# Last layer: the square of m moves from ScalarE to GpSimd, and three engines' orders are adapted

## The edit

The square of m is computed by GpSimd, as the product of the copy with itself, and no longer by ScalarE from PSUM. It is GpSimd's first operation of each half, ahead of the layer normalisation of an earlier tile. ScalarE only copies m. VectorE computes the scale of the output before the sum of squares instead of behind it. TensorE's values, which overwrite m in PSUM, no longer wait for the square.

```diff
 (GpSimd)
+            def m_square(t, s):
+                full, freed = t + FULL, t + FREED
+                pool.compute_val(full)
+                pool.compute_val(freed)
+                pool.wait_ge(const_ready, 9)
+                pool.wait_ge(ss_ready[s], freed)
+                pool.wait_ge(m_raw_ready[s], full)
+                pool.tensor_tensor(square[s][:], m_raw[s][:], m_raw[s][:], ALU.mult).then_inc(sq_ready[s], 1)
+
...
             def graph(before, now, nxt):
                 for s, other, ending, summed in ((0, 1, now, before), (1, 0, nxt, now)):
+                    if nxt is not None:
+                        m_square(nxt, s)
                     if summed is not None:
                         norm_rows(ATTN_ITS + summed, other)
                     if nxt is not None:
 (TensorE)
             def graph_values(t, s):
-                pe.wait_ge(sq_ready[s], t + FULL)
                 pe.wait_ge(m_raw_ready[s], t + FULL)
                 project_rows(s, 3, xt[s], WG, g_part).then_inc(v_psum[s], 1)
 (ScalarE)
-            def m_square(t, s):
-                act.wait_ge(ss_ready[s], t + FREED)
-                act.wait_ge(m_psum[s], t + FULL)
-                act.activation(square[s][:], psum[s][:, 3, :], ACT.Square).then_inc(sq_ready[s], 1)
-
...
                     if nxt is not None:
-                        m_square(nxt, s)
                         m_copy(nxt, s)
                     if ending is not None:
                         gt1(ending, other, 0)
 (VectorE)
                         gt0(ending, other, 0)
+                    if now is not None:
+                        output_scale(now, s)
                     if nxt is not None:
                         head_squares(nxt, s)
-                    if now is not None:
-                        output_scale(now, s)
```

## The computation

```python
m = embs @ map_w.T + map_b
sem = m.reshape(b, s, h, dk).transpose(0, 2, 1, 3)            # 8 heads of 32
norm = jnp.maximum(jnp.linalg.norm(sem, axis=-1, keepdims=True), COS_EPS)
n = sem / norm
cos = jnp.einsum('bhsd,bhtd->bhst', n, n)
...
cos_adj = (cos > THRESHOLD).astype(embs.dtype)
...
p_attn = jax.nn.softmax(scores, axis=-1) * keep
adj = cos_adj * p_attn
...
x = _layernorm(x + _L3_gnn_ref(x, adj, ...), axis=-1)
```

## The kernel as it stood

| | before |
|---|---|
| time, median of 3 (range) | 2618.74 us (2618.68 to 2621.25) |
| the profiled execution: its time, its span | 2618.11 us, 2616.3 us |
| TensorE busy in the span | 2580.7 us (99%) |
| VectorE busy | 2085.3 us (80%) |
| ScalarE busy | 2062.8 us (79%) |
| GpSimd busy | 1115.1 us (43%) |
| in 2000 to 2041 us of the span, inside the graph layer: TensorE, VectorE, ScalarE, GpSimd busy | 40.69, 34.02, 34.70, 13.36 us of 41.00 |
| granted TensorE clock | 1.00 in that stretch |

### Profiler output for the unedited kernel

How to read it: one execution, slowest core, us unless ns; L and a number is a source line. 1 busy time by engine, 2 the same in 40 slices (tenths; PEclk the granted TensorE clock), 3 DMA queues, 4 the chain that set the end, 5 groups by cost and what they waited for, 6 DMA issues and landing times.

```text
span 2616.3 us, 94739 instructions
## 1 busy us (share of the span) xinstructions
PE 2580.7 (99%) x32414; PEld 2382.7 (91%) x32414; DVE 2085.3 (80%) x6063; ACT 2062.8 (79%) x7685; POOL 1115.1 (43%) x1673
## 2 busy tenths in 40 slices
PE   9999999999999999999999999999999999999998
PEld 8999999999999999989999999988888888888887
DVE  6877777787777777877777878878888888888887
ACT  6777777777777777767777777778888888888886
POOL 3454544454444445544545454523333333332332
PEclk9999999999999999999999999999999999999999
DMA  2222222222222222222221222111122112122211
GB/s 84 68 60 68 60 68 60 66 65 81 63 64 64 64 64 64 64 79 64 62 66 60 68 60 68 60 60 59 56 61 62 55 58 63 55 59 62 59 55 45
DMA packets 232608, 164.82 MB, mean 63 GB/s; under 512 B 80376, under 2 KB 232568, under 8 KB 232568
## 3 DMA queue, kind: packets, MB, share of 16 engines
q1 hardware_dynamic: 232568, 164.31, 21.5%
HBM read 97.15 MB, written 67.11 MB: 63 GB/s over the span
## 4 chain that ended last, share of the span: by engine, by line
PE 87%; ACT 7%; DVE 3%; issue 1%; SPq 0%; DMA 0%; POOL 0%; ACTq 0%; DVEq 0%; POOLq 0%
PE psum L526 50%; PE psum L559 9%; PE psum L621 7%; PE psum L597 7%; ACT probs_all L1014 6%; PE psum L727 6%; PE psum L744 3%; PE psum L721 2%; DVE neg_max L1245 2%; PE psum L762 1%; PE psum L772 1%; DVE probs_all L1255 1%; PE psum L535 1%; SPq L330 0%; ACT probs_all L921 0%
## 5 line engine op out<-in xcount | busy, mean ns | idle before, releaser
L921 ACT ACTIVATE probs_all<-probs_all,neg_max 128x128 f32<-128x128 f32 x1536 | 596.0, 389 | 2.3 <-DVE neg_max L1132 2.1
L406 POOL TENSOR_TENSOR probs_all<-probs_all,rcp 128x512 f32<-128x512 f32 x192 | 199.7, 1040 | 703.2 <-DVE rcp L1138 703.2
L1014 ACT ACTIVATE probs_all<-psum,neg_max 128x128 f32<-128x128 f32 x1024 | 359.6, 377 | 116.0 <-DVE neg_max L1245 116.0
L430 POOL TENSOR_SCALAR x_new<-y_sum,neg_mean,rstd 128x256 f32<-128x256 f32 x510 | 284.2, 565 | 157.6 <-ACT rstd L944 157.6
L1146 DVE COPY probs_t_all<-psum 128x512 f32<-128x512 f32 x192 | 132.8, 692 | 258.0 <-PE psum L559 257.4
L935 ACT ACTIVATE ot_hi<-psum 128x512 fp32r<-128x512 f32 x192 | 114.7, 597 | 269.7 <-PE psum L621 269.7
L1255 DVE SCALAR_TENSOR_TENSOR probs_all<-psum,probs_all 128x128 f32<-128x128 f32 x1024 | 253.1, 287 | 50.4 <-ACT probs_all L1014 49.0
L921 ACT ACTIVATION_READ_ACCUMULATOR probs_all<-probs_all,neg_max 128x1 f32 x1536 | 287.2, 187 | 0.0
L1132 DVE TENSOR_REDUCE neg_max<-probs_all 128x4 f32<-128x512 f32 x384 | 263.6, 687 | 13.3
L1126 DVE TENSOR_TENSOR probs_all<-psum,mask_add 128x512 f32<-128x512 f32 x384 | 261.5, 681 | 0.7 <-PE psum L597 0.7
L413 POOL TENSOR_TENSOR x_keep<-stage,bias_rows 128x512 f32<-128x512 f32 x192 | 245.2, 1277 | 3.2 <-DMA bias_rows<-in_attn_bo 1.8
(11 more groups left out here) (140 smaller groups left out, 7498.2 us busy)
## 6 DMA issues: line engine op xcount, KB each, us to landing
x_mid<-x_new SPq DMA_DIRECT2D x192, 256.0 KB, 2.1
stage<-x_mid SPq DMA_DIRECT2D x192, 256.0 KB, 2.7
stage<-in_x SPq DMA_DIRECT2D x64, 256.0 KB, 2.7
x_keep<-x_mid SPq DMA_DIRECT2D x64, 256.0 KB, 2.7
out<-x_new SPq DMA_DIRECT2D x64, 256.0 KB, 2.1
mask_words<-in_adj SPq DMA_DIRECT2D x256, 32.0 KB, 2.3
raw_w<-in_attn_w SPq DMA_DIRECT2D x2, 1024.0 KB, 6.4
raw_w<-in_gcn_w SPq DMA_DIRECT2D x1, 1024.0 KB, 6.0
```

Of the source, the lines that this page charges most:

```text
L430: last = pool.tensor_scalar(x_new[s][:, b * D:(b + 1) * D], y_sum[s][:, b * D:(b + 1) * D], neg_mean[s][:, b:b + 1], rstd[s][:, b:b + 1], ...
L921: last = act.activation(probs[s][:, b, h, :], probs[s][:, b, h, :], ACT.Exp, bias=neg_max[s][:, b * H + h:b * H + h + 1], accum_out=row_su ...
L1014: last = act.activation(probs[s][:, p, i, :], psum[s][:, 2 * p + q, b * N:(b + 1) * N], ACT.Exp, bias=neg_max[s][:, p * 4 + i:p * 4 + i + ...
```

## Measured

About level: a run takes 0.14% more time than it did.

The changed kernel takes 2623.99 us (median of 20 runs, 2621.76 to 2626.65) against 2620.22 us for the kernel before (20 runs beside it, 2618.68 to 2621.39): ratio 1.0014, 95% interval 1.0008 to 1.002. It is slower by about 3.8 us. Two disturbed executions are left out everywhere: one profiled execution of an experiment (5407 us; that kernel was profiled anew) and one of the kernel before beside the experiments (3738.73 us, mean granted clock 0.605).

A forecast was written before the change was run, and what follows sets the result against it. TensorE's queue, broken once per half by maxima, exponentials and gates, was taken to bound the last layer (13.92 us per half). ScalarE's freed time lay off that path, so the terms summed to 0 us: 2618.5 us, range 2612 to 2624.

The forecast's parts named there:

- The sum is 0 us: Last layer: all terms together change nothing, give or take a few hundredths of a microsecond per half.
- The number: Whole kernel: 2618.5 us, range 2612 to 2624; chance 0.12 faster by over 0.2%, 0.77 within, 0.11 slower by over 0.2%.
- ScalarE's freed 0.64 us: Each half of the last layer: ScalarE's wait before copy L1022 grows from 0.21 to about 0.85 us, nothing after it moves.
- The later sum of squares: VectorE, each half: starts about 0.67 us later; logarithm and root still end before the exponentials, which had waited 0.57 us.
- The normalisation of the earlier tile: GpSimd, each half: moves behind the square, some 5 us later, with over 10 us to spare.
- GpSimd's price: GpSimd, each half: the square takes about 1.28 us, priced by its full two-operand sum, in a 6.38 us idle stretch.
- The rival: Each half: later square and sum push logarithm and root past 0.57 us slack; 0.15 us more per half, about 2628 us.

## Looking back

### Why the prediction was right in the loop and wrong in the sum

**Main cause.** The change costs 3.8 us (2623.99 against 2620.22 us, ratio 1.0014), and it costs them on one tile of 64, the first of the last layer. With that tile alone squared by ScalarE again the kernel took 2620.5 us, ratio 0.9997 to the kernel before; with that tile alone squared by GpSimd in the kernel before it took 2623.62 us, ratio 1.0012. At the entry into the layer there is no other work behind which the chain square, sum of squares, logarithm and root, product n_rows, transposes could run, so TensorE's wait for n_rows grew from 0.94 to 2.91 us. With the first tile on ScalarE the loss is gone but nothing is won, since in the loop TensorE is the limit (busy 40.69 of 41.00 us before) and ScalarE's freed time became waiting.

**"The sum is 0 us": wrong.** The step that failed is the scope: every term was worked out for one half in the middle of the loop and taken for 64. The filling of the pipeline was put at nothing without a reason, though the change lengthens the dependence chain there; it measured 3.25 us in the traces. From rows of before it could have been priced. In that kernel the sum of squares started 0.69 us after ScalarE's square did; on GpSimd the copy (0.58 us, and the hand-over) comes first and then the square (1.04 us). And GpSimd still had x_new of the last attention tile to do when the copy was ready: x_new ended at 1711.97 us, the copy at 1710.78 us. With the square put ahead of x_new TensorE's wait fell from 2.91 to 1.94 us and the kernel took 2622.06 us. So one half of the 1.97 us is the longer chain and the other is the queue.

**The number: near by luck.** 2618.5 us with a range to 2624 us was forecast, and 0.77 went to a change within 0.2%; 2623.99 us and 0.14% lie just inside. But no term of the sum stood for the loss: the range was wide enough for a cost that nobody had seen. Of the 5.49 us between forecast and measurement 1.48 us are the kernel before itself, whose median of three runs was 2618.74 us and of twenty 2620.22 us.

**What 2 us of wait turned into.** The entry, from the last copy of attention values to the fourth copy of keys in the last layer, grew by 3.25 us (53.44 to 56.69 us) in the traces: 1.97 us are the added wait, 0.94 us fall in a stretch at half clock, and 0.33 us are a longer half behind it, which three kernels with a late first tile show (14.92 or 14.93 us against 14.60 us) and whose cause is open. In the changed kernel's trace TensorE's clock was granted at 0.50 for 3.4 us, from 1.7 us behind the end of its wait of 2.91 us on, and the first 16 score products took 1.24 us instead of 0.73 us. With 2.17 us of idle products in the wait that half clock did not come and the entry took 55.76 us, 0.93 us less, but the timed median was 2623.88 us, so in the timed runs its share is not shown. The Trainium skill, page "TensorE: Matmul & The Clock Gate", Part 1, says that the default state is throttled and that activity releases the throttle; the trace agrees, with the granted clock at 0.50 behind the idle 2.91 us and at 1.00 behind the idle 0.94 us of the kernel before. Where a half clock comes behind idleness varies: with the first tile alone on GpSimd in the kernel before, one of 3.4 us began 9.1 us behind the wait for n_rows, after two more waits of 0.85 and 0.43 us. The last 0.51 us lie in the 60 halves behind (835.26 to 835.77 us) and gather evenly, 0.26 us in the first 30. They do not come from the squares there: with all of these on GpSimd the same stretch took 835.25 us in one kernel, and with all of them on ScalarE 835.85 us in another. The traces show two lengths, about 835.3 and 835.8 us, and the three kernels with the longer one all have a late first tile; the kernel with idle products had a late first tile and the shorter length. Why is open.

**The loop: right.** ScalarE's freed 0.64 us was said to become a wait for TensorE's transposes: that wait grew from 0.21 to 0.70 us, and the half stayed at 13.92 us. It did not reach the 0.85 us of the forecast, since successive operations of ScalarE overlap: in the kernel before the copy started 0.48 us behind the start of the square, so 0.48 us and not 0.64 us were freed. The later sum of squares was said to stay within the slack of the exponentials: it started at 2005.42 us, 1.84 us behind the transposes of the gates (1.08 us before), and the exponentials' wait for their maxima shrank from 0.57 to 0.35 us, but did not vanish. The normalisation of the earlier tile did move as said: it began 4.50 us ahead of the transposes of the gates (2009.26 and 2013.76 us) and now begins 1.33 us behind them (2004.91 and 2003.58 us), 5.8 us later, and is not felt.

**GpSimd's price: too high.** I took 1.28 us from its two-operand sum; the square of one tile with itself took 1.04 us. A nearer row of the kernel before was the product n_rows, with a broadcast second operand, at 1.05 us. The Trainium skill, page "GPSIMD Engine Reference", section 4.1, calls GpSimd about twice as slow as VectorE for two-input elementwise work. The rows agree roughly: the sum y_sum took 1.28 us on GpSimd in the last layer and 0.69 us on VectorE, in the attention layers and once at the end of the last layer. For the square there is no row of VectorE to compare. In the loop neither price matters, since GpSimd waits 7.16 us before the square; at the entry each tenth is paid.

**The rival: right in kind, wrong in place.** The strongest way to slower was said to be a late square that pushes past the exponentials' slack in each half, with 2628 us. A late square it was, but once, and in front of the transposes.

### What to carry to other kernels

Moving an operation to an idle but slower engine is free only where other work covers the longer chain. Price such a move twice: once in the steady loop, by the slack there, and once where the pipeline fills, where the whole chain and whatever is queued ahead on the new engine are paid in full. A remedy that keeps the loop as it is: let the old engine do the first tile. Here it gave back the 3.8 us and no more (2620.5 and 2621.01 us in two sets of runs, ratios 0.9997 and 1.0002): where another engine is the limit, freed time on this one buys nothing.

### What the runs showed of the hardware

An idle stretch of TensorE can be followed by a slow one: 2.91 us of idleness came before 3.4 us at a granted clock of 0.50, while 0.94 and 1.94 us in the same place did not. Each kernel has one trace, so how regular this is is not shown. It does not have to come at once, as the 9.1 us of the kernel with only its first tile on GpSimd show.

Half clock also comes in the kernel before, elsewhere. Inside the attention layers TensorE waits 6.41 us for a load, and the clock falls while it waits. First two rows of its timeline, then a stretch of it (start and end, length, busy us and count of PE, PEld, DVE, ACT and POOL, granted clock, DMA share, GB/s):

```profile
1164.05 0.69 PE L559 MATMUL psum<-ident,stage 64*128 64x64 f32 x8 [6.41 <-DMA stage<-x_mid]
...
1165.36 2.05 PE L597 MATMUL psum<-kt,qt 64*128 64x128 f32 x16
```

```profile
1160.80:1167.60 6.80, 3.55 (x42) 3.35 (x44) 1.34 (x3) 1.19 (x2) 0.00 (x0) 0.50 0.46 126
```

The 16 products took 2.05 us where the same took 1.11 us at full clock a little earlier (1149.62 us). All six undisturbed traces have this wait (6.41 us in the kernel before, 6.66 us in the changed one) and half clock around it. It does not last equally long: about 6.8 us in the kernel before, but about 10.2 us in the trace of the kernel with its first tile on ScalarE. So a mean granted clock of 0.997 instead of 0.998 does not tell of half clock at the entry: that trace had 0.997 and none there. Over the runs of the kernel before beside the experiments those with 0.997 took 2620.07 to 2623.04 us (median 2621.87 us) and those with 0.998 took 2619.08 to 2621.46 us (median 2619.93 us); which stretch made the difference is not shown.

The product of a 128x512 tile with itself took 1.04 us on GpSimd, the sum of two different tiles of that size 1.28 us, in the same loop.
